# Weight preparation split over the first steps, and the calls of a step reordered, in a Mamba-2 block kernel

## The chip, the cores and the metric

The kernel runs on 1 core of one Trainium2 chip. The metric is the device time of one launch in microseconds. Three timed runs of the kernel before took 2693.52, 2696.63 and 2696.76 us, so its time is the median, 2696.63 us. The engines are named as in the profile: PE is TensorE (PEld its weight loads), DVE is VectorE, ACT is ScalarE, POOL is GpSimd, and SP is SyncE, which here only issues DMAs.

## The reference

One block of a Mamba-2 style network over 8 images of 256 channels and 64 x 64 pixels, all in float32:

```python
mu = mean(x, axis=1); var = mean((x - mu) ** 2, axis=1)
xn = (x - mu) * rsqrt(var + 1e-05) * ln_w + ln_b            # layer norm over the channels
zxbcdt = einsum('bchw,dc->bdhw', xn, in_proj_w)              # 1160 outputs: z 512, xBC 640, dt 8
xBC = silu(depthwise_conv3x3(xBC, conv_w) + conv_b)          # xs 512, B 64, C 64
dt = softplus(dt + dt_bias); A = -exp(A_log)                 # 8 heads of 64 channels
Acs = cumsum(dt * A)                                         # along the 4096 tokens, chunked
Y_diag = einsum('cln,csn,hcls,cshp->clhp', C, B, exp(Acs_l - Acs_s) masked, xs * dt)
Y_off  = C @ (state carried from the chunks before) * exp(Acs)
y = Y_diag + Y_off + D * xs
y = y * silu(z); y = y * rsqrt(mean(y * y) + 1e-05) * rms_w
out = x + einsum('bld,cd->blc', y, out_proj_w)
```

## The kernel before

The 64 groups of 512 tokens (8 lines of an image, 8 groups to an image) pass through a software pipeline. A step `t` of the pipeline works on several groups at once: the layer norm of groups t+2 and t+1, the input projections and the 3 x 3 convolution of group t, the decays of group t-1, the attention-like part of group t-2 in four chunks of 128 tokens, and the output projection and store of group t-3. Each engine has its own list of calls for a step, written by hand in a function `step(t)`, and runs it strictly in order; engines meet only over semaphores. `steps` (L93) runs the lists: some steps written out, a hardware loop of 7 turns with 8 steps each (`Fori`), and the last steps written out again. So each compute engine has a branch back once in eight steps; SP is unrolled.

What the work of a step is, by function: `mean` (L375) and `var` (L384) multiply by a matrix of 1/256 into the bank m_ps; `center` (L895), `square`, `rstd_of` (L620), `norm` and `xn_upper`/`xn_lower` make xn as two float16 halves. `project_u(t, m)` (L393) makes five blocks of 128 channels: blocks 0 to 2 go to u_ps and are convolved on DVE (`convolve`, L996, nine taps each, L1020), blocks 3 and 4 go to a_ps, ACT multiplies each tap (`taps`, L770) and POOL adds them (`add_taps`, L1208). `project_z` (L419), `project_dt` and `project_out` (L460) are the other projections. The chunk work is `exponents` (L475: one matmul into the single bank d_ps), `exps` (L670, ACT), `masked` (L945, DVE), `off` (L516), `off_scale`, `diag` (L531, L535), `sum_y`, `state` (L550), `new_state`, `g_and_b` (L489, L490), `small`, `x_turn` (L504), `x_tokens`, `x_skip`; then `gate`, `normalise`, `y_upper`, `y_rest`, and SP's transposing DMA `turn_y`.

Five PSUM banks or pairs are shared by several users in turn. M_USES and A_USES list the users of m_ps and a_ps in order, and `bank_free` waits for the reader of the user before. So the second half of project_out waits until `rstd_of` has read the variance.

Before the first step all weights are prepared, on DVE: they are scaled so that they fill the float16 range and split in two halves. The largest entry is found with reductions over the partitions' rows (L843), a transpose and a matmul with ones on PE (L370, L372). The raw weights lie in the room of `z`. Also made there: the constant rows of sum_s and sum_q (L860, L864), which turn running sums into exponents, and skip_w. PE, ACT and POOL wait for the semaphore w_scaled before their first step.

## Time and profile before

| What | Value |
|---|---|
| Median of the timed runs | 2696.63 us |
| The profiled execution, its span | 2698.98 us, 2697.2 us |
| Granted PE clock, mean | 0.987 |
| PE busy | 2576.4 us, 96% |
| DVE busy | 2553.7 us, 95% |
| ACT busy | 2409.5 us, 89% |
| POOL busy | 2453.0 us, 91% |
| DMA engines, mean over the span | 66 GB/s |

The busy shares are of the span. The ends of PE's matmuls are modelled, so the start of the next group of matmuls is the better measure of how long one took. The span is about 1.8 us shorter than the execution's own time. In the profile's 40 slices of 67 us each, every engine stands at 0.4 or less in the first, at 0.8 or more in all others but the last, and at 0.3 to 0.7 in the last. A stretch of the steady middle is one step for every 39.57 us.

### The profile page before, as it was taken

Reading aid. Unit: us, or ns where it says so; the run is one execution under the profiler, and the core shown is the slowest. Engines: PE = TensorE matmul, PEld = TensorE weight load, DVE = VectorE, ACT = ScalarE, POOL = GpSimd, SP = SyncE. Lnnn points to the kernel's source line nnn. Section 1 sums busy time; section 2 is a strip of 40 time slices with the busy share of each in tenths; the row PEclk is TensorE's granted clock in tenths of the full one; section 3 lists DMA queues with packets and bytes.
Section 4 is the critical chain, followed back from the end, with each engine's and each line's share of the span. In section 5 each row is a group of like instructions: output and inputs, shape, how many; then the busy total and the mean of one; then the engine's idle time right before and its main releaser. Section 6 shows DMA issues by size and latency. Waiting matters only on the chain.

```text
span 2697.2 us, 71670 instructions
## 1 busy us (share of the span) xinstructions
PE 2576.4 (96%) x22275; PEld 1538.8 (57%) x22275; DVE 2553.7 (95%) x4562; ACT 2409.5 (89%) x4456; POOL 2453.0 (91%) x2474
## 2 busy tenths in 40 slices
PE   2799999999999999999999999999999999999997
PEld 1356656656655656656655556655655555665654
DVE  4899999999999999999999999999999999999984
ACT  2799999989998999989999899998999999999984
POOL 2799999999999999999999899999999999999983
PEclk9799999999999999999999999999999999999998
DMA  1013222323322222322322322332322322322322
GB/s 57 9 35 79 69 62 73 76 56 73 77 66 62 71 64 69 81 51 73 78 66 60 74 65 66 81 65 59 75 70 58 81 63 61 81 65 57 73 65 72
DMA packets 349146, 177.85 MB, mean 66 GB/s; under 512 B 299313, under 2 KB 299313, under 8 KB 348593
## 3 DMA queue, kind: packets, MB, share of 16 engines
q1 hardware_dynamic: 348720, 172.77, 27.7%
q8 instruction: 195, 3.19, 0.5%
q14 instruction: 231, 1.88, 0.2%
HBM read 68.87 MB, written 33.55 MB: 38 GB/s over the span
## 4 chain that ended last, share of the span: by engine, by line
PE 71%; issue 9%; POOL 9%; DVE 8%; ACT 2%; DMA 0%; DVEq 0%; POOLq 0%; SPq 0%; ACTq 0%
PE m_ps L460 9%; PE y_ps L535 7%; PE u_ps L407 6%; PE y_ps L516 6%; PE a_ps L407 5%; PE m_ps L419 5%; POOL acc L1208 5%; PE y_ps L531 4%; PE a_ps L419 4%; PE s_ps L550 4%; DVE acc L1020 4%; PE d_ps L475 4%; PE m_ps L381 3%; PE t_ps L504 3%; PE s_ps L489 3%
## 5 line engine op out<-in xcount | busy, mean ns | idle before, releaser
L1208 POOL TENSOR_TENSOR acc<-acc,pr 128x504 f32<-128x504 f32 (+4 forms) x1104 | 1228.7, 1116 | 54.3 <-issue 10.0
L1020 DVE SCALAR_TENSOR_TENSOR acc<-u_ps,cw_sb,acc 128x504 f32<-128x504 f32 (+5 forms) x1656 | 1129.7, 688 | 8.4
L770 ACT ACTIVATE pr<-a_ps,cw_sb 128x504 f32<-128x504 f32 (+2 forms) x1024 | 665.0, 673 | 46.4 <-POOL acc L1208 42.4
L460 PE MATMUL m_ps<-ynt,wo_sb 128*128 128x512 f16 x1536 | 359.5, 385 | 34.4 <-issue 29.0
L670 ACT ACTIVATE d_ps<-d_ps 128x512 f32<-128x512 f32 x512 | 299.6, 585 | 66.4 <-PE d_ps L475 56.8
L945 DVE SCALAR_TENSOR_TENSOR em<-d_ps,gm_btok 128x512 f32<-128x512 f32 x512 | 346.1, 676 | 1.3 <-ACT d_ps L670 1.3
L1131 POOL TENSOR_TENSOR yb<-yb,z 128x512 f32<-128x512 f32 x256 | 326.6, 1276 | 18.8 <-DVE yb L962 18.8
L535 PE MATMUL y_ps<-xdt,em 128*64 128x64 f32 x8192 | 328.1, 222 | 0.0
L535 PEld LDWEIGHTS y_ps<-xdt,em 128*64 128x64 f32 x8192 | 311.7, 138 | 0.0
L407 PE MATMUL u_ps<-xn,w_sb 128*128 128x512 f16 x1152 | 285.2, 384 | 6.5 <-DVE acc L1020 6.5
L1131 POOL TENSOR_TENSOR xd<-xdt,dec 128x512 f32<-128x512 f32 x256 | 267.8, 1046 | 25.4 <-DVE xdt L919 24.3
L460 PEld LDWEIGHTS m_ps<-ynt,wo_sb 128*128 128x128 f16 x1536 | 150.3, 99 | 224.8 <-issue 43.9
L516 PE MATMUL y_ps<-st,ct 128*128 128x256 f32 x992 | 255.2, 380 | 1.8 <-DVE st L978 1.3
L531 PE MATMUL y_ps<-skip_w,xs 128*64 128x128 f32 x2048 | 214.2, 286 | 6.3 <-DVE yb L954 5.9
L407 PEld LDWEIGHTS u_ps<-xn,w_sb 128*128 128x128 f16 x1152 | 113.9, 99 | 161.0 <-issue 42.3
L1131 POOL TENSOR_TENSOR yb<-yb,dx 128x256 f32<-128x256 f32 x256 | 187.5, 733 | 19.3 <-DVE yb L954 19.3
L475 PE MATMUL d_ps<-sum_q,sum_s 96*128 96x512 bf16 x512 | 196.8, 384 | 7.7 <-DVE em L945 7.5
L516 PEld LDWEIGHTS y_ps<-st,ct 128*128 128x128 f32 x992 | 178.8, 190 | 34.0 <-DVE st L978 1.7
L1131 POOL TENSOR_TENSOR sd<-st,dec 128x256 f32<-128x256 f32 x248 | 152.6, 615 | 46.6 <-DVE st L978 46.5
L419 PE MATMUL m_ps<-w_sb,xn 128*128 128x512 f16 x768 | 189.1, 382 | 3.2 <-ACT rstd L620 2.5
L407 PE MATMUL a_ps<-xn,w_sb 128*128 128x512 f16 x768 | 188.6, 382 | 1.6 <-ACT pr L770 1.5
L1131 POOL TENSOR_TENSOR xc<-xc,rstd 128x1024 f32<-128x1024 f32 x64 | 151.2, 2363 | 42.1 <-ACT rstd L622 42.1
(134 smaller groups left out, 5278.3 us busy)
## 6 DMA issues: line engine op xcount, KB each, us to landing
xb<-in_x SPq DMA_DIRECT2D x64, 512.0 KB, 4.5
xr<-in_x SPq DMA_DIRECT2D x64, 512.0 KB, 4.1
out<-xr SPq DMA_DIRECT2D x64, 512.0 KB, 3.5
sum_s<-pieces SPq DMA_DIRECT2D x768, 2.0 KB
sum_q<-pieces SPq DMA_DIRECT2D x384, 4.0 KB, 1.7
ynt<-yh SPq DMA_TRANSPOSE x256, 3.2
z<-in_w_in SPq DMA_DIRECT2D x1, 1160.0 KB, 5.3
z<-in_w_out SPq DMA_DIRECT2D x1, 512.0 KB, 5.8
```

The lines of the kernel that those rows point to most:

```text
L407: last = pe.matmul(dst, w_sb[:, a, k, DINNER + m * P:DINNER + (m + 1) * P], xn[:, t.j % 4, b, k, :], start=i + k == 0, stop=i == len(SPLIT ...
L419: last = pe.matmul(dst[:, 0, :], xn[:, n.j % 4, b, k, c * P:(c + 1) * P], w_sb[:, a, k, 0:DINNER], start=i + k == 0, stop=i == len(SPLIT) ...
L460: last = pe.matmul(m_ps[:, 0, :], wo_sb[:, a, k, m * P:(m + 1) * P], ynt[:, n.j % 2, b, k, :], start=i + k == 0, stop=i == len(SPLIT) - 1 ...
L475: pe.matmul(d_ps[:, 0, :], sum_s[0:SROWS, n.j % 2, tok], sum_q[0:SROWS, k, j * HH:(j + 1) * HH, :].rearrange("p h q -> p (h q)"), start=Tr ...
L516: last = pe.matmul(y_ps[:, 0, i * HALF:(i + 1) * HALF], ct[:, i, n.j % 2, k * P:(k + 1) * P], s, start=True, stop=True)
L531: pe.matmul(y_ps[q:q + P // 2, 0, j * P:(j + 1) * P], xs[:, n.j % 2, j, k * P + q:k * P + q + P // 2], skip_w[:, j, :], start=True, stop=F ...
L535: last = pe.matmul(y_ps[q:q + P // 2, 0, h * HD:(h + 1) * HD], em[:, k % 2, h, q:q + P // 2], xdt[:, k % 2, h * HD:(h + 1) * HD], start=no ...
L770: last = act.activation(pr[:, add % NPR, r:r + nr, u0:u1], src[:, r:r + nr, u0:u1], ACT.Copy, scale=w)
L945: dve.scalar_tensor_tensor(em[:, k % 2, 4 * j:4 * j + 4, :], heads(d_ps[:, 0, :], h=4), 1.0, gm[:, k % 2, :].unsqueeze(1).to_broadcast([P, ...
L1020: last = dve.scalar_tensor_tensor(dst, src[:, r:r + nr, u0:u1], w, dst, ALU.mult, ALU.add)
L1131: pool.tensor_tensor(out_, a, b, op).then_inc(sem[name], 1)
L1208: last = pool.tensor_tensor(dst, dst, pr[:, q % NPR, r:r + nr, u0:u1], ALU.add)
```

## The change

It does three things.

**Weights in two parts.** The preparation becomes two functions that DVE calls inside its steps. `weights_in`, in step -1 after the centering of group 0, scales and splits the input weights, the layer-norm weights and the convolution weights and releases w_in_ready. `weights_out`, in step 1 after the fourth tap of group 1, does the output weights, sum_s, sum_q and skip_w and releases w_out_ready. The transposes of the largest entries move on PE into `largest`, called in the same two steps, and use y_ps instead of m_ps.

**Waits.** PE, ACT and POOL no longer wait for all weights at their start. PE's first projection waits for w_in_ready, ACT's first `xn_upper` for the scaled layer-norm weights, ACT's first `silu_z` and SP's first placing of sums for w_out_ready. SP loads only the input side first (six transfers), then images, and the other five transfers two steps later.

**Order.** Every engine's list of calls is written in another order. On PE the step now starts at `off(t, 0)`; the calls from project_out's first half to the variance stand at the end of the step before. Their number and shape are the same. The written-out steps before the loop start one earlier, those behind it end one earlier.

```diff
-            pe.wait_ge(w_scaled, 2)
+            def largest(t):
+                if t.known in (FIRST, FIRST + 2):
...
+                    pe.wait_ge(w_peak, 9 if late else 4)
+                    pe.transpose(y_ps[0:n, 0, 0:P], peak[:, 2, lo:lo + n], ident[:]).then_inc(w_peak_moved, 1)
+                    pe.wait_ge(w_peak, 11 if late else 6)
+                    pe.matmul(y_ps[:, 0, 0:n], ones[0:n, :], peaks[0:n, 1:1 + n],
+                              start=True, stop=True).then_inc(w_peak_moved, 1)
...
             def step(t):                                      # PE
-                project_out(t - 1, 0)
-                x_turn(t, 0)
                 off(t, 0)
-                exponents(t, 0, 0)
-                var(t - 1)
-                project_u(t, 0)
+                state(t, 0)
                 project_out(t - 1, 1)
                 exponents(t, 0, 1)
+                largest(t - 1)
                 diag(t, 0)
...
                 state(t, 1)
+                x_turn(t, 2)
+                exponents(t, 1, 1)
                 project_u(t, 3)
+                off(t, 2)
+                project_dt(t)
+                exponents(t, 2, 0)
                 g_and_b(t, 2)
+                diag(t, 2)
                 state(t, 2)
+                exponents(t, 2, 1)
                 decays(t)
...
+                project_out(t, 0)
+                exponents(t + 1, 0, 0)
+                x_turn(t + 1, 0)
+                project_u(t + 1, 0)
+                var(t)
...
             def step(t):                                      # ACT
+                rms_of(t, 0)
+                exps(t, 0, 0)
+                taps(t - 1, 12, 13)
+                normalise(t, -1)
+                taps(t - 1, 13, 14)
+                y_upper(t, -1)
                 rstd_of(t - 1)
...
+            def halves(raw, dst, scale, step):                # DVE
+                dve.tensor_scalar(raw, raw, scale, None, ALU.mult).then_inc(w_step, 1)
+                dve.wait_ge(w_step, step)
+                dve.tensor_copy(dst[:, 0], raw).then_inc(w_step, 1)
+                dve.wait_ge(w_step, step + 1)
+                dve.tensor_tensor(dst[:, 1], raw, dst[:, 0], ALU.subtract).then_inc(w_step, 1)
+            def weights_in(t):
+                if t.known != FIRST:
+                    return
+                dve.wait_ge(in_loaded, 16 * 6)
...
+                halves(w_raw, w_sb, wscale[:, 1, 0:1], 4)
...
+                dve.nop().then_inc(w_in_ready, 1)
+            def weights_out(t):
+                if t.known != FIRST + 2:
+                    return
+                dve.wait_ge(w_loaded, 16 * 5)
...
+                halves(wo_raw, wo_sb, wscale[:, 1, 2:3], 11)
...
+                dve.nop().then_inc(w_out_ready, 1)
...
-            pool.wait_ge(w_loaded, 16 * 11)
-            pool.wait_ge(w_scaled, 2)
```

First place, PE from its first instruction. `peak` and `peaks` hold the largest entries, xb is a loaded group, sq its squares. Before:

```order
L370 MATMUL m_ps<-ident,peak 3x128
L372 MATMUL m_ps<-peaks,ones 128x3
L381 MATMUL m_ps<-xb,mean_w 128x512 x2
L390 MATMUL m_ps<-sq,mean_w 128x512 x2
L381 MATMUL m_ps<-xb,mean_w 128x512 x2
L390 MATMUL m_ps<-sq,mean_w 128x512 x2
L407 MATMUL u_ps<-xn,w_sb 128x512 x12
L407 MATMUL a_ps<-xn,w_sb 128x512 x6
```

and now:

```order
L400 MATMUL m_ps<-xb,mean_w 128x512 x2
L409 MATMUL m_ps<-sq,mean_w 128x512 x2
L389 MATMUL y_ps<-ident,peak 2x128
L391 MATMUL y_ps<-peaks,ones 128x2
L400 MATMUL m_ps<-xb,mean_w 128x512 x2
L428 MATMUL u_ps<-xn,w_sb 128x512 x6
L409 MATMUL m_ps<-sq,mean_w 128x512 x2
L428 MATMUL u_ps<-xn,w_sb 128x512 x6
```

The mean and variance of group 0 stand ahead of the largest entries, and the first projection ahead of the variance of group 1.

Second place, DVE in step 1. L1061 and L1070 are taps of the convolution (L1011 and L1020 before), L911 to L868 the output weights. Before, these taps stood without anything between them:

```order
L1011 TENSOR_SCALAR acc<-u_ps,cw_sb,cb_sb 128x512
L1020 SCALAR_TENSOR_TENSOR acc<-u_ps,cw_sb,acc 128x512
L1020 SCALAR_TENSOR_TENSOR acc<-u_ps,cw_sb,acc 128x8x63 x2
L1020 SCALAR_TENSOR_TENSOR acc<-u_ps,cw_sb,acc 128x512
L1020 SCALAR_TENSOR_TENSOR acc<-u_ps,cw_sb,acc 128x8x63 x4
```

and now:

```order
L1061 TENSOR_SCALAR acc<-u_ps,cw_sb,cb_sb 128x512
L1070 SCALAR_TENSOR_TENSOR acc<-u_ps,cw_sb,acc 128x512
L1070 SCALAR_TENSOR_TENSOR acc<-u_ps,cw_sb,acc 128x8x63 x2
L911 TENSOR_SCALAR z<-z,rms_sb 128x256 x4
L915 TENSOR_REDUCE peak<-z 128x1 x2
L917 SCALAR_TENSOR_TENSOR peak<-peak 128x1
L857 TENSOR_REDUCE peaks<-y_ps 1x1
L859 TENSOR_SCALAR peaks<-ident,peaks 1x1
L861 TENSOR_SCALAR wscale<-y_ps 128x1
L921 RECIPROCAL wscale<-wscale 128x1
```

The output weights now stand between the fourth and the fifth tap of group 1; behind the rows shown follow their three passes, the tables and the skip weights.

Third place, PE around the entry of the loop (the branch at L96), which is also where each turn of it begins. Before:

```order
L475 MATMUL d_ps<-sum_q,sum_s 128x512
L504 MATMUL t_ps<-ident,xs 128x128 x4
L407 MATMUL a_ps<-xn,w_sb 128x512 x6
L96 UNCONDITIONAL_BRANCH
L96 ISA
L283 ISA
L460 MATMUL m_ps<-ynt,wo_sb 128x512 x12
```

and now:

```order
L496 MATMUL d_ps<-sum_q,sum_s 128x512
L525 MATMUL t_ps<-ident,xs 128x128 x4
L428 MATMUL u_ps<-xn,w_sb 128x512 x6
L409 MATMUL m_ps<-sq,mean_w 128x512 x2
L96 UNCONDITIONAL_BRANCH
L96 ISA
L537 MATMUL y_ps<-st,ct 128x256 x2
L565 REGISTER_ALU
L568 REGISTER_ALU
L571 MATMUL s_ps<-xd,gm_btok 64x256 x2
L286 ISA
L481 MATMUL m_ps<-ynt,wo_sb 128x512 x12
```

The branch has moved behind the variance (L409), and `state` (L571) follows `off` (L537) there.

## Rows read from the trace of the kernel before

**Rows 1.** Windows: stretch; us (instructions) busy of PE, PEld, DVE, ACT, POOL; clock; DMA

```profile
986.42:1308.58 322.16, 317.72 (x2785) 191.26 (x2784) 315.28 (x566) 299.72 (x557) 305.22 (x307) 1.00 0.29 68
...
1026.16:1105.30 79.14, 79.14 (x698) 47.85 (x697) 78.26 (x138) 74.85 (x140) 75.58 (x75) 1.00 0.30 73
...
1145.14:1229.45 84.31, 80.04 (x697) 47.67 (x696) 80.19 (x149) 75.00 (x140) 78.14 (x85) 1.00 0.29 64
...
60.93:119.41 58.48, 38.94 (x153) 15.85 (x152) 49.55 (x72) 39.92 (x67) 46.14 (x41) 0.74 0.01 1
```

**Rows 2.** Waits around one loop edge (1181 to 1201): us, times, longest

```profile
PE m_ps L460 <- issue: 3.1, 1, 3.1
...
PE m_ps L460 <- ACT rstd L620: 0.8, 1, 0.8
```

**Rows 3.** Timeline of the start: start us, us, engine, line, operation

```profile
6.21 0.65 SPq L301 DMA_DIRECT2D xb<-in_x  x1
...
18.96 0.16 DVE L846 SCALAR_TENSOR_TENSOR peak<-peak 128x2 f32<-128x2 f32 x1
...
21.14 3.25 DVE L864 TENSOR_SCALAR sum_q<-before_pair,picks 128x512 bf16<-128x512 f32 x8
...
24.30 0.15 DVE L867 TENSOR_SCALAR wscale<-m_ps 128x3 f32<-128x3 f32 x1
...
25.23 1.43 DVE L879 TENSOR_SCALAR z<-z,wscale 128x2320 f32<-128x2320 f32 x1
...
30.58 0.75 DVE L879 TENSOR_SCALAR z<-z,wscale 128x1024 f32<-128x1024 f32 x1
...
34.19 3.78 PE L381 MATMUL m_ps<-xb,mean_w 128*128 128x512 f32 x4 [13.26 <-DVEq L893]
...
38.00 1.22 DVE L900 TENSOR_TENSOR xc<-xb,m_ps 128x1024 f32<-128x1024 f32 x1 [3.93 <-PE m_ps L381]
...
52.55 1.22 DVE L900 TENSOR_TENSOR xc<-xb,m_ps 128x1024 f32<-128x1024 f32 x1 [13.33 <-POOL xn L1131]
...
60.93 0.81 DVE L1011 TENSOR_SCALAR acc<-u_ps,cw_sb,cb_sb 128x512 f32<-128x512 f32 x1 [7.16 <-PE u_ps L407]
```

**Rows 4.** Source view of the image loads, landing

```profile
DMA to landing us min/median/max: 3.8/4.5/6.2
```

**Rows 5.** Source view of L843, the reductions: ns min/median/max

```profile
L843 DVE TENSOR_REDUCE peak<-z x4: 1208/1884/2560, 11.6 to 17.7; 128x1 f32<-128x2320 f32 x2, 128x1 f32<-128x1024 f32 x2
```

**Rows 6.** Source view of L828, the scalings by rms_w

```profile
L828 DVE TENSOR_SCALAR z<-z,rms_sb x4: 333/627/784, 9.1 to 10.9; 128x256 f32<-128x256 f32 x4
```

**Rows 7.** Source view of L1123, GpSimd's last selects

```profile
L1123 POOL TENSOR_SCALAR_AFFINE_SELECT pairs<-pairs x1: 755/755/755, 9.3 to 9.3; 128x128 f32<-128x128 f32 x1
```

**Rows 8.** Timeline of PE in one ordinary step

```profile
1084.45 1.03 PE L516 MATMUL y_ps<-st,ct 128*128 128x256 f32 x4
1085.31 0.60 PE L504 MATMUL t_ps<-ident,xs 128*128 128x128 f32 x4
...
1087.11 0.87 PE L535 MATMUL y_ps<-xdt,em 128*64 128x64 f32 x24
1087.81 0.60 PE L550 MATMUL s_ps<-xd,gm_btok 128*64 128x256 f32 x4
...
1095.06 0.87 PE L535 MATMUL y_ps<-xdt,em 128*64 128x64 f32 x24
1095.86 0.49 PE L489 MATMUL s_ps<-ct,bt 128*128 128x128 f32 x2
...
1096.29 0.38 PE L475 MATMUL d_ps<-sum_q,sum_s 96*128 96x512 bf16 x1
...
1097.81 1.03 PE L516 MATMUL y_ps<-st,ct 128*128 128x256 f32 x4
1098.77 0.65 PE L550 MATMUL s_ps<-xd,gm_btok 128*64 128x256 f32 x4
1099.35 0.39 PE L475 MATMUL d_ps<-sum_q,sum_s 96*128 96x512 bf16 x1
```

More of the change, by code:

```diff
@@ L93, in steps @@
 def steps(eng, body):
-    for j in range(FIRST - 1, J0):
+    for j in range(FIRST - 2, J0):
         body(At(j, 0))
@@ L98, in steps @@
             body(At(j, i))
-    for j in range(J0, J0 + LAST - (J0 + GPB * LOOPS) + 3):
+    for j in range(J0, J0 + LAST - (J0 + GPB * LOOPS) + 2):
         body(At(j, LOOPS))
 def unrolled(body):
-    for j in range(FIRST - 2, LAST + 3):
+    for j in range(FIRST - 1, LAST + 5):
         body(At(j, 0))
@@ L313, in place @@
                     sp.wait_ge(sem[ready], count(ready, n))
+                    if n.known == 0:
+                        sp.wait_ge(w_out_ready, 1)
                     sp.wait_ge(sem["d_done"], count("d_done", n - 1, 3))
@@ L346, in step @@
             def step(t):
[L347 to L359 removed]
+                place_last(t - 2, 0)
+                place(t - 3, 2)
+                store(t - 3)
+                load(t - 2)
+                turn_y(t - 2, 0)
+                place_last(t - 2, 2)
+                turn_y(t - 3, 3)
+                place_last(t - 2, 1)
+                turn_y(t - 2, 1)
+                turn_y(t - 2, 2)
+                constants(t - 3)
+                load_residual(t - 3)
+                place(t - 2, 0)
+                place(t - 2, 1)
             unrolled(step)
@@ L366, in _ @@
         def _(pe):
-            pe.wait_ge(const_ready, CONSTS)
-            pe.wait_ge(w_loaded, 16 * 11)
-            pe.wait_ge(w_peak, 6)
-            pe.transpose(m_ps[0:3, 0, 0:P], peak[:, 2, :], ident[:]).then_inc(w_peak_moved, 1)
-            pe.wait_ge(w_peak, 8)
-            pe.matmul(m_ps[:, 0, 0:3], ones[0:3, :], peaks[0:3, 1:4], start=True, stop=True).then_inc(w_peak_moved, 1)
-            pe.wait_ge(w_scaled, 2)
+            pe.wait_ge(const_ready, 1)
+            def largest(t):
+                if t.known in (FIRST, FIRST + 2):
+                    late = t.known - FIRST > 0
+                    lo, n = (2, 1) if late else (0, 2)
+                    if not late:
+                        pe.wait_ge(const_ready, CONSTS)
+                    pe.wait_ge(w_peak, 9 if late else 4)
[3 more added lines that the diff above has]
+                              start=True, stop=True).then_inc(w_peak_moved, 1)
             def mean(t):
@@ L566, in step @@
                 project_u(t, 1)
-                state(t, 0)
                 project_z(t, 2)
```

314 lines of the change are left out of this document (152 added, 162 removed).

## The prediction, made before the changed kernel ran

> **What bounds the kernel now.** I read the busy shares first, then stretches of whole steps, then the waits around one place that stands out, and last the first 60 us in order of time. TensorE is busy for 96% of the span and VectorE for 95%, so two engines may set the pace. A stretch of two ordinary steps settles which: in 79.14 us TensorE is busy for all 79.14 and VectorE for 78.26 [rows 1]. A step takes 39.57 us, TensorE never waits in it, and VectorE has 0.44 us a step to spare. The eight steps of one image take 322.16 us, not 8 x 39.57 = 316.6. Most of the 5.6 us is lost in the two steps that hold the loop's back edge: 84.31 us where two others take 79.14, so 5.17 us [rows 1]. The waits there name it: TensorE stands 3.1 us at its own branch (an "issue" wait before L460) and 0.8 us more because ScalarE, late from its own branch, has not read the variance bank (L620) [rows 2].
>
> The rest is the start. Nothing but weight preparation happens until 34.19, when TensorE takes the first mean; the second group is centered at 52.55 and the first convolution tap runs at 60.93 [rows 3]. From there to 119.41 VectorE is busy 49.55 of 58.48 us and GpSimd 46.14 [rows 1]; the 16 tap additions of a group, one after the other on GpSimd, and the layer norm behind them set the pace, not VectorE.
>
> **The start, part by part.** The anchor is the centering of group 1 (52.55 before), since the first ScalarE taps wait for group 1's layer norm in both orders. What is its time now?
> The first image load is issued at 6.21 behind eleven small transfers [rows 3]; five leave, at about 0.5 us each (an estimate from eleven within 6.2), so it is issued at about 3.8. It lands 3.8 to 6.2 later [rows 4], at 7.6 to 10; I take 9.5, since it lands behind the input weights. Mean: 34.19 to 38.00, so 3.8 [rows 3], center starts at 13.3. From one center to the next the layer norm alone needs 52.55 - 38.00 = 14.55 [rows 3], so 27.9 if nothing else holds it. The weights do: VectorE starts on them after the first center, at 14.6. Small scalings 0.3; two of the four reductions, the long ones, 2 x 2.56 [rows 5], to 20.0; the two trips over TensorE about 2.0, an estimate (the reductions had ended at 18.96 and the table fill that follows the second operand of the trips started at 21.14 [rows 3]); wscale to the scaled layer-norm weights 25.23 - 24.30 = 0.9 [rows 3], to 23; the three passes over w_raw 30.58 - 25.23 = 5.35 [rows 3], two small scalings 0.4: 28.8. So group 1 is centered at about 29, limited by the input weights, against 52.55: 23.5 us earlier. ScalarE and GpSimd no longer wait for weights at all, but their first work is the layer norm, so that is inside this number.
> One more gain goes to VectorE alone: projection 0 now stands ahead of the second variance on TensorE, so convolution starts some 2.5 us after the anchor and not 60.93 - 52.55 = 8.4 after it [rows 3], 6 us of lead.
>
> What is moved, not removed: the output weights, the tables and the skip weights. Their VectorE time before was four scalings 2.5 (4 x the median 0.63) [rows 6], the two short reductions 2 x 1.21 = 2.4 [rows 5], the tables 3.2 from 21.14 to 24.30 [rows 3] and some 0.9 for the two small steps ahead of them, three passes over wo_raw 5.35 x 1024/2320 = 2.4, skip weights 0.5, and a second trip over TensorE of 2.0, the last two estimates: 13.9, call it 14 us, now after the fourth tap of group 1. What covers it: the 6 us lead and VectorE's idle time between 60.93 and 119.41, 58.48 - 49.55 = 8.9 [rows 1], 14.9 in all. It just fits. TensorE stands at the second transpose meanwhile, ahead of projections 1 and 3 of group 1; these were needed only when ScalarE had finished group 2's layer norm, some 7 us later, so that costs nothing unless VectorE is late. The SP queue passes five loads behind image load 2, some 35 us before they are used: nothing. The group-0 waits on w_out_ready fall in step 2, after all of it.
>
> The row that speaks against a free ride is L828: four equal scalings of SBUF data took 0.33 at best and 0.78 at worst [rows 6], and the 0.78 ran beside GpSimd's selects at L1123, 0.76 each [rows 7]; the quickest had GpSimd idle. GpSimd was idle for the rest of the old preparation; now it adds taps beside it. Priced by these rows: 0.45 for each such piece that meets GpSimd. In the input part one pass of 2.58 meets GpSimd's last layer-norm piece, about 2 us on the anchor. In the output part eighteen pieces (4 scalings, 3 passes, 1 + 8 tables, 2 skips) meet tap additions about half the time, since GpSimd is in its layer norm then: 9 x 0.45 = 4, of which I charge 3.5. Start: -23.5 + 2 + 3.5 = -18. Bounds: -23.5 with no meeting; the other end is the second rival.
>
> **The ordinary step.** The same instructions run in another cyclic order, so what can change is TensorE's changeovers, VectorE's stalls and the loop's edge. Changeovers, read as start to start: the row after `off` comes 0.86 later, but 0.96 where it is `state` (L550) [rows 8]; a diagonal's last part takes 0.80 before anything else and 0.70 before `state` [rows 8]. Before, `state` stood three times behind an `off` or a projection and once behind a diagonal; now once behind an `off` and three times behind a diagonal. 2 x 0.1 + 2 x 0.1 = 0.4: TensorE's step is 39.57 - 0.4 = 39.17. VectorE's is 39.13 busy plus gaps of 0.1 or so, so the step can fall to about 39.27: -0.3. In the three steps of an image where a ring of lines wraps or the loop turns, VectorE has more pieces and I give nothing for this. Five steps x 0.3 = 1.5 an image.
> The edge: the 3.1 of TensorE stays, wherever its branch stands. The 0.8 should go: ScalarE now turns before the first exponentials of the step, while TensorE still has turns, a projection and the variance (3.4 us) and its own branch ahead, so the bank is read in time. -0.8 an image. Together 2.3 an image, and 58 ordinary steps are 7.25 images: -16.7. Bounds: VectorE's 315.28 an image plus a branch of its own (1.5) is 316.8, at most -5.4 an image, -39; no reason excludes a loss, since every chain through one bank has less room than before (fourth rival); nearest to the rows is the middle.
> The end: the last group's output still follows its last transposed store in the same order, 0 (2 either way, an estimate).
>
> Sum: the profiled run's 2698.98 (span 2697.2 and 1.8 around it) - 18 - 16.7 = 2664.3; the median of the timed runs lies 2.35 below that run, so 2662.
>
> **Rivals.** (A) The steps do not shorten: VectorE, with 0.44 us to spare, and the rigid chains take back all that the changeovers give. For it: the stretch with 78.26 of 79.14 [rows 1]. Against: nothing waited for VectorE there. 2696.6 - 18 = 2678.6.
> (B) VectorE and GpSimd take turns through the whole output part: each of eighteen pieces waits for an addition of 1.1 to 1.25 us. The part then lasts some 14 + 18 x 0.7 = 27 us instead of 14, its cover is 14.9, so 12 come through, with 1 more of the anchor's: start -11, steps as forecast. 2696.6 - 11 - 16.7 = 2669.
> The Trainium skill's page "SBUF — State Buffer", section "Who interferes with whom", says that such a VectorE operation and a GpSimd one never share the port pair: whichever starts first blocks the other for its whole length. By that rule every piece pays, which is (B); L828's 0.33 against 0.78 agrees with it in kind. By the rows alone half of them meet and the start is -18.
> (C) Slower: the exponent chain. d_ps is one bank: exponent matmul, ScalarE's exponential, VectorE's mask, next matmul. The closest two stood 99.35 - 96.29 = 3.06 apart with no wait [rows 8]; now chunk 2's two stand state 0.58 + diag 1.42 + transposes 0.45 + 0.22 = 2.7 apart, while the chain unloaded takes about 1.8 (an estimate: 0.4 to ScalarE, 0.6 there, 0.7 on VectorE) and each of the two may be 0.7 into another piece: up to 3.2. If this and its neighbours cost more than 0.4 + 18/58 = 0.7 us a step, the kernel is slower. At 1.0: (1.0 - 0.4) x 58 = +35, -18: 2713.
> (D) A wait of about 0.7 a step cancels the start: no change.
>
> **How the numbers follow.** Forecast 45%, A 22%, B 16%, C 12%, D 5%. 0.2% (5.4 us) is what a measurement of this kernel can tell from no change. Forecast, A and B are all faster: 0.83; same 0.05; slower 0.12. The likeliest case by itself runs from 2648 (start -23.5, steps -25) to 2674. The range takes in A and B and most of the unpriced waits: 2642 to 2692; C and half of D are left out.
>
> **What would show it.** Right: center of group 1 at 28 to 32 us; first tap on VectorE 2 to 3 us behind; silu of group 0 (L730) 16 to 20 us earlier than before; two ordinary steps in 78.4 to 78.7 us; no ScalarE wait on TensorE after the branch. Wrong: VectorE's output part lasting over 20 us (B), TensorE busy below its stretch in an ordinary step with waits for L945's counterpart (C), or step lengths of 39.57 (A). A first center much later than 14 us would mean that the image load is slow beside the weights.

## The result, and the profile after

| | before | changed |
|---|---|---|
| Median of the timed runs (range) | 2696.59 us (2693.52 to 2698.08) | 2702.07 us (2696.95 to 2707.08) |
| Ratio, 95% interval | | 1.0020 (1.0014 to 1.0027) |
| Span and mean granted clock of the profiled run | 2697.2 us, 0.987 | 2701.1 us, 0.981 |

The forecast was 2662, faster. The kernel became 0.2% slower, outside the range. The span is cut here at the first matmul of `project_out(t, 0)` of groups 0, 8, 56 and 63, read from TensorE's timeline:

| stretch | before | changed | difference |
|---|---|---|---|
| start of the span to the first output projection | 181.55 | 169.55 | -12.0 |
| first eight steps (no branch in them) | 318.42 | 316.32 | -2.1 |
| six images, a branch in each | 1935.94 | 1954.38 | +18.4 |
| last seven steps | 248.48 | 247.84 | -0.6 |
| from there to the end | 12.8 | 13.0 | +0.2 |

The sum is +3.9, as the spans say. The start gains two thirds of what was forecast, the plain steps gain, and the six images with a branch lose it all. (One reading of the profile before has to be put right: in its second slice of 67 us TensorE, ScalarE and GpSimd stand at 0.7, so the slow start reaches beyond the first slice.) The windows of the changed kernel (stretch; us, instructions; clock; DMA), from one first output projection to another, answer to [rows 1]:

```profile
811.20:899.92 88.72, 81.88 (x699) 49.16 (x697) 80.40 (x148) 74.99 (x140) 78.16 (x85) 0.96 0.28 63
978.22:1057.05 78.83, 78.12 (x699) 48.12 (x696) 78.47 (x141) 74.69 (x142) 75.61 (x76) 1.00 0.32 68
1136.17:1226.58 90.41, 82.98 (x699) 49.27 (x697) 80.41 (x148) 74.88 (x140) 78.16 (x85) 0.94 0.27 62
```

The middle row is two plain steps: TensorE's busy time fell from the 79.14 of [rows 1] to 78.12 with one matmul record more. The outer rows are two steps with the branch: 88.72 and 90.41 us against 84.31 in [rows 1], and two things differ. TensorE idles 7 us, and the granted clock is 0.96 and 0.94. Its waits in the last of these windows (us, times, longest), which answer to [rows 2]:

```profile
PE d_ps L496 <- DVE em L995: 3.2, 3, 2.6
PE s_ps L571 <- issue: 2.1, 1, 2.1
PE y_ps L537 <- issue: 1.2, 1, 1.2
PE y_ps L552 <- DVE yb L1004: 1.0, 1, 1.0
```

The 0.8 us for ScalarE's `rstd` has gone, as forecast. The 3.1 of TensorE's own branch is now 1.2 and 2.1. New is the first row: 2.6 us in which TensorE waits for VectorE's mask `em`; the wait for `yb` in the last row was 0.4 before. VectorE's timeline there says why:

```profile
1172.29 0.72 DVE L1070 SCALAR_TENSOR_TENSOR acc<-u_ps,cw_sb,acc 128x504 f32<-128x504 f32 x1
1175.62 1.22 DVE L948 TENSOR_TENSOR xc<-xb,m_ps 128x1024 f32<-128x1024 f32 x1 [2.61 <-issue]
1176.76 0.68 DVE L995 SCALAR_TENSOR_TENSOR em<-d_ps,gm_btok 128x512 f32<-128x512 f32 x1
```

VectorE stands 2.61 us at its branch, waiting for nothing the profile shows, then centers, then masks. Before, it stood 1.47 us, and the mask was in front of the branch:

```profile
1181.98 0.67 DVE L945 SCALAR_TENSOR_TENSOR em<-d_ps,gm_btok 128x512 f32<-128x512 f32 x1
1184.12 1.22 DVE L900 TENSOR_TENSOR xc<-xb,m_ps 128x1024 f32<-128x1024 f32 x1 [1.47 <-issue]
```

TensorE behind these pauses, changed kernel (start, us, [idle before]):

```profile
1177.50 0.61 PE L496 MATMUL d_ps<-sum_q,sum_s 96*128 96x512 bf16 x1 [2.61 <-DVE em L995]
1177.90 2.76 PE L428 MATMUL a_ps<-xn,w_sb 128*128 128x512 f16 x6
...
1188.50 1.10 PE L537 MATMUL y_ps<-st,ct 128*128 128x256 f32 x4 [1.20 <-issue]
1191.69 1.12 PE L571 MATMUL s_ps<-xd,gm_btok 128*64 128x256 f32 x4 [2.09 <-issue]
1192.74 5.19 PE L481 MATMUL m_ps<-ynt,wo_sb 128*128 128x512 f16 x12
```

In a plain step the six matmuls of a projection take 1.46 us, here 2.76; the twelve of L481 take 5.19, and 2.76 in the same place before. The windows show the clock: the changed kernel first, then before.

```profile
1178.00:1182.00 4.00, 4.00 (x16) 1.91 (x15) 4.00 (x9) 2.32 (x8) 3.39 (x4) 0.67 0.01 1
1192.00:1198.00 6.00, 6.00 (x17) 1.79 (x13) 0.59 (x2) 0.00 (x0) 5.77 (x7) 0.53 0.02 4
```

```profile
1190.00:1196.00 6.00, 6.00 (x27) 3.08 (x24) 4.71 (x11) 2.21 (x5) 5.76 (x7) 1.00 0.03 7
```

After its pauses TensorE runs at the lower of its two levels (1.2 GHz, not 2.4) for some microseconds. The trace has twelve such stretches in the six pairs of the changed kernel, two at every edge, and three in those of the kernel before. Over the six pairs the mean granted clock is 0.956 changed and 0.990 before.

The start, VectorE's timeline of the changed kernel, which answers to [rows 3]:

```profile
11.92 1.22 DVE L948 TENSOR_TENSOR xc<-xb,m_ps 128x1024 f32<-128x1024 f32 x1 [11.92 <-PE m_ps L400]
...
25.05 4.45 DVE L868 TENSOR_TENSOR w_sb<-z,w_sb 128x2320 f16<-128x2320 f32 x1
...
29.95 1.22 DVE L948 TENSOR_TENSOR xc<-xb,m_ps 128x1024 f32<-128x1024 f32 x1 [0.21 <-DVE a_sb L902]
...
58.16 2.42 DVE L911 TENSOR_SCALAR z<-z,rms_sb 128x256 f32<-128x256 f32 x4
60.62 2.35 DVE L915 TENSOR_REDUCE peak<-z 128x1 f32<-128x1024 f32 x2
...
69.08 2.67 DVE L931 TENSOR_SCALAR sum_s<-pairs,picks 128x1024 bf16<-128x1024 f32 x1
71.67 6.09 DVE L935 TENSOR_SCALAR sum_q<-before_pair,picks 128x512 bf16<-128x512 f32 x8
77.68 0.47 DVE L938 TENSOR_SCALAR skip_w<-ident,dskc_sb 128x128 f32<-128x128 f32 x2
78.29 3.86 DVE L1070 SCALAR_TENSOR_TENSOR acc<-u_ps,cw_sb,acc 128x512 f32<-128x512 f32 x5
```

Group 1 is centered at 29.95 (52.55 before). The output part lasts from 58.16 to 78.15: 20.0 us, not 14. Its table fills take 2.67 + 6.09; the eight of `sum_q` took 3.25 in [rows 3], and `sum_s` 0.75 before:

```profile
20.47 0.75 DVE L860 TENSOR_SCALAR sum_s<-pairs,picks 128x1024 bf16<-128x1024 f32 x1
```

TensorE, meanwhile and behind it, by windows:

```profile
58.16:78.15 19.99, 6.80 (x39) 3.09 (x39) 18.61 (x29) 7.11 (x10) 14.67 (x12) 0.59 0.00 1
78.15:111.01 32.86, 19.60 (x74) 9.32 (x74) 26.97 (x38) 18.91 (x33) 18.67 (x17) 0.79 0.06 17
```

It is busy 6.80 of 20 us, at 0.59 of its clock, and VectorE 18.61.

### The profile page after: what moved, and what is told of

Same layout as the page of the kernel before. It is cut to its first block and busy times, and to the rows that moved or that the text cites. A ratio compares the mean times of both kernels' runs of the same rounds, so it can differ in the third digit from the quotient of the medians.

```text
span 2701.1 us, 71680 instructions
## 1 busy us (share of the span) xinstructions
PE 2548.1 (94%) x22278; PEld 1552.0 (57%) x22278; DVE 2565.5 (95%) x4567; ACT 2396.0 (89%) x4455; POOL 2461.7 (91%) x2474
## 5 line engine op out<-in xcount | busy, mean ns | idle before, releaser
L1070 DVE SCALAR_TENSOR_TENSOR acc<-u_ps,cw_sb,acc 128x504 f32<-128x504 f32 (+5 forms) x1656 | 1136.7, 692 | 12.8
L481 PE MATMUL m_ps<-ynt,wo_sb 128*128 128x512 f16 x1536 | 368.8, 392 | 14.0 <-issue 11.9
L481 PEld LDWEIGHTS m_ps<-ynt,wo_sb 128*128 128x128 f16 x1536 | 148.2, 100 | 205.9 <-issue 56.8
L537 PE MATMUL y_ps<-st,ct 128*128 128x256 f32 x992 | 255.9, 380 | 8.9 <-issue 6.8
L728 ACT ACTIVATE t_ps<-yb,rms 128x512 f32<-128x512 f32 x256 | 177.5, 693 | 62.3 <-DVE dx L976 40.3
L537 PEld LDWEIGHTS y_ps<-st,ct 128*128 128x128 f32 x992 | 182.6, 190 | 70.7 <-issue 37.4
L440 PE MATMUL a_ps<-w_sb,xn 128*128 128x512 f16 x768 | 186.7, 379 | 2.3 <-ACT pr L796 2.3
```

Of the source, the lines that this page charges most:

```text
L440: last = pe.matmul(dst[:, 0, :], xn[:, n.j % 4, b, k, c * P:(c + 1) * P], w_sb[:, a, k, 0:DINNER], start=i + k == 0, stop=i == len(SPLIT) ...
L481: last = pe.matmul(m_ps[:, 0, :], wo_sb[:, a, k, m * P:(m + 1) * P], ynt[:, n.j % 2, b, k, :], start=i + k == 0, stop=i == len(SPLIT) - 1 ...
L537: last = pe.matmul(y_ps[:, 0, i * HALF:(i + 1) * HALF], ct[:, i, n.j % 2, k * P:(k + 1) * P], s, start=True, stop=True)
L1070: last = dve.scalar_tensor_tensor(dst, src[:, r:r + nr, u0:u1], w, dst, ALU.mult, ALU.add)
```

## The experiments

All ratios are to the kernel before, run on the same chip. The runs were spread over five chips, on which the kernel before has medians of 2695.7 to 2697.2 us, so a difference in microseconds between two rows is good to about 1.5. One table for all of them, over the six pairs of steps that hold the branch: how long VectorE and GpSimd stand at their branch (a GpSimd stand below 1.2 is what shows beyond another wait), the mean length of a pair, TensorE's idle time in it, the mean granted clock. The lengths and stands are read from the timelines, the clock from the trace's clock record without rounding (the recorded expectations use 0.953 for the changed kernel, a mean of figures with two decimals). b_all to s_tables are explained further down.

| kernel | VectorE | GpSimd | pair | idle | clock | median | ratio, 95% |
|---|---|---|---|---|---|---|---|
| before | 1.5 to 1.8 | 1.5 to 1.8 | 84.8 | 3.9 | 0.990 | 2696.6 | |
| changed | 2.6 to 3.0 | 1.7 to 2.1 | 89.6 | 7.3 | 0.956 | 2702.1 | 1.0020 (1.0014, 1.0027) |
| e1 | hidden | 1.6 to 2.8 | 88.2 | 6.9 | 0.968 | 2693.9 | 0.9988 (0.9979, 0.9998) |
| e2 | 1.3 to 1.6 | 1.4 to 1.7 | 85.4 | 4.6 | 0.990 | 2703.2 | 1.0022 (1.0013, 1.0032) |
| e3 | 1.8 to 2.1 | under 1.2 | 86.1 | 6.5 | 0.990 | 2690.1 | 0.9970 (0.9961, 0.9980) |
| e4 | 1.5 to 1.8 | 1.5 to 1.8 | 85.7 | 4.0 | 0.980 | 2699.0 | 1.0006 (0.9997, 1.0016) |
| before, no loop | none | none | 80.6 | 0.5 | 1.000 | 2672.2 | 0.9912 (0.9895, 0.9928) |
| order, no loop | none | none | 80.6 | 2.1 | 1.000 | 2668.9 | 0.9900 (0.9884, 0.9917) |
| changed, no loop | none | none | 80.5 | 2.1 | 1.000 | 2662.6 | 0.9871 (0.9855, 0.9888) |
| p_dve | 2.6 to 2.8 | 1.7 to 1.9 | 89.0 | 7.4 | 0.962 | 2701.1 | 1.0018 (1.0009, 1.0028) |
| b_all | 3.4 to 3.6 | 2.6 to 2.8 | 89.9 | 8.6 | 0.953 | 2704.3 | 1.0025 (1.0015, 1.0035) |
| b_tensor | 2.6 to 2.8 | 1.7 to 1.9 | 87.5 | 7.0 | 0.974 | 2691.3 | 0.9974 (0.9965, 0.9984) |
| b_gpsimd | 1.9 to 2.2 | under 1.2 | 87.3 | 6.6 | 0.974 | 2695.4 | 0.9994 (0.9984, 1.0004) |
| g_apart_branches | 2.5 to 2.9 | under 1.2 | 88.9 | 8.3 | 0.965 | 2698.6 | 1.0004 (0.9995, 1.0014) |
| g_apart_tensor | 1.9 to 2.1 | under 1.2 | 86.3 | 5.8 | 0.970 | 2686.6 | 0.9959 (0.9945, 0.9973) |
| g_code | 1.8 to 2.0 | under 1.2 | 87.8 | 6.8 | 0.968 | 2695.8 | 0.9993 (0.9984, 1.0003) |
| g_best | 1.9 to 2.0 | under 1.2 | 86.4 | 6.1 | 0.974 | 2674.9 | 0.9914 (0.9898, 0.9931) |
| s_tables, no loop | none | none | 80.5 | 2.1 | 1.000 | 2650.8 | 0.9830 (0.9814, 0.9846) |

A pair is its own work (80.1 us in the old order, 78.5 in the new: pair less idle, without a loop), plus the idle time, plus (1 - clock) x pair. Changed: 78.5 + 7.3 + 3.9 = 89.7 for 89.6 measured; before 80.1 + 3.9 + 0.8 = 84.8; e3 78.5 + 6.5 + 0.9 = 85.9 for 86.1. The worst are b_all and g_apart_branches, 1.4 and 1.0 over. So against before the changed pair gives 1.6, loses 3.4 to pauses and 3.1 to the clock.

**e1: VectorE's branch behind the mask** (the changed kernel otherwise)

```diff
-                center(t - 1)
-                masked(t - 1, 3, 0)
                 convolve(t - 1, 18, 19)
...
                 convolve(t, 17, 18)
+                center(t)
+                masked(t, 3, 0)
```

> The changed kernel; only the place of VectorE's branch in its list moves: center and masked(3,0), the first two calls of a turn, become the last two of the turn before. The order of VectorE's instructions stays. Theory T: the two steps around the loop's edge take 89.8 us instead of 84.3 because TensorE's exponents(3,1) waits 2.6 us for a mask that stands behind VectorE's branch, and the clock falls after it. Then the two steps fall by 4 to 6 us, seven turns, and the kernel takes 2660 to 2675. Rival R1 (the new order is packed so tightly that any disturbance costs this much) and rival R2 (TensorE's own branch now splits off from state and costs more there): 2695 to 2705.

It gave 8 us, not 27 to 42; that is a little less time than R1 and R2 allowed (2695 to 2705), too. The stand went from the mask to the next thing that TensorE needs: `PE s_ps L510 <- DVE st L1028`, 1.9 us.

**e2: the mask behind VectorE's branch, in the kernel before**

```diff
                 center(t - 1)
+                masked(t - 1, 3, 0)
...
-                masked(t, 3, 0)
```

> The kernel before; only masked(3,0) is moved from the last call of a VectorE step to the second of the next, behind center, as in the changed kernel. Theory T: 2.6 to 5 us more in each of seven turns, 2715 to 2732, with TensorE waiting some 2.5 us for L945 right behind the branch, ordinary steps 39.6 as before or a little longer. R1 and R2: within 5 us of 2697.

It costs 6.4 us where the theory had 19 or more and the rivals at most 5. TensorE does wait for the mask here, 1.4 to 1.8 us at each edge, but its own stand shrinks at the same time, and a pair is only 0.6 us longer: 3.5 us of the whole. VectorE's stand is 1.5 here and not 2.7. The other half lies in the plain steps, 39.73 instead of 39.64 each.

**e3 and e4: one half of the change each.** e3 has all five new `step` orders and the weights as before; e4 the split weights, in the old orders:

```diff
+                weights_in(t - 1)
...
-                convolve(t, 3, 5)
+                convolve(t, 3, 4)
+                weights_out(t - 1)
+                convolve(t, 4, 5)
```

> All weights prepared at the start as before, the calls of all engines in the new order. The start alone was worth some 20 us by the traces (center of group 1 at 29.95 instead of 52.55), so order alone should be 2702 + 20 = 2722 (2715 to 2727) by T, R1 and R2 alike. Rival R3 (the start gave nothing in the end, the split weights cost as much later): 2702.

> Weights in two parts as in the changed kernel, but the calls of all engines in the order of before. T, R1, R2: 2696.6 - 20 = 2677 (2672 to 2683), edges at 84.3 per two steps. R3: 2690 to 2697.

Both expectations fell. The order alone is faster by 6.7 us, the weights alone gain nothing, and together they are worse than either: what costs is neither half by itself. First output projection: 176.49 and 176.62, 5 us each. What e4 wins there its six images lose again: 1943.9 us instead of 1935.9, most of it in the pairs. In e3 the order costs TensorE 2.6 us of idle time a pair, but its clock stays at 0.990.

**No loop: every step written out**

```diff
-    for j in range(FIRST - 2, J0):
-        body(At(j, 0))
-    with eng.Fori(0, LOOPS) as i:
-        for j in range(J0, J0 + GPB):
-            body(At(j, i))
-    for j in range(J0, J0 + LAST - (J0 + GPB * LOOPS) + 2):
-        body(At(j, LOOPS))
+    for j in range(FIRST - 2, LAST + 2):
+        body(At(j, 0))
```

> The changed kernel with its 36 or so steps written out on every engine, so that no engine ever branches; the same instructions in the same order otherwise. Theory B (the loss sits at the branch of the loop, six times: an image with a branch in it takes 325.8 us from output projection to output projection, the first one, without, 316.5): six times 9.3 go, 2702 - 56 = 2646 us (2635 to 2660), no output projection is more than 41 us behind the one before it until the end, and the granted clock stays whole between 150 and 2650 us. Rival N (the later images are longer because an image is then stored and loaded beside them, or their planes are masked; the branch costs what the issue waits show, some 3 us, hidden in part): 2702 - 18 = 2684 or more, two steps in eight still at 42 us or more. Rival F (code that is written out has to be fetched all the same): the time is not below 2690.

> The kernel before, written out in the same way. Theory B: 322.8 us for an image with a branch against 318.6 for the first: 2697 - 25 = 2672 us (2662 to 2682), and the changed kernel without a loop is then 1.0% faster than this one, close to what was forecast for the two with a loop (1.3%). Rival N: 2685 or more, and the change stays without a gain (its kernel without a loop within 0.3% of this one). Rival F: no gain at all.

> Only the new order, with the weights of before, written out. It parts the start from the branch: with the loop, the order alone is 6.6 us faster than before, and the split weights on top of it cost 12. Theory B: 2690 - 6 x 5.7 = 2656 us, that is 8 to 12 us above the changed kernel without a loop (whose first output projection is 6.9 us earlier) and 14 to 18 below before without a loop. Rival S (the split of the weights costs time by itself, in the start or in what it leaves behind, loop or none): this kernel is the fastest of the three, by 5 us or more.

The branch costs the kernel before 24 us and the changed one 39. Without it the change is 9.6 us faster, in the direction forecast. That gain is the start's: the first output projection comes at 170.83 instead of 180.01, while an image takes 318.1 us instead of 318.5, so hardly anything of the 0.3 us a step is left when the steps are written out. No engine has an issue wait at the place where it branched: VectorE goes from L1065 at 1160.94 to L943 at 1161.60 with nothing between. The windows of the changed kernel without a loop, the plain steps and then a pair that held the branch:

```profile
966.69:1045.21 78.52, 78.05 (x698) 48.15 (x696) 78.13 (x140) 74.27 (x142) 75.19 (x75) 1.00 0.29 70
1124.84:1205.33 80.49, 78.46 (x699) 48.11 (x697) 79.86 (x148) 73.85 (x139) 77.41 (x85) 1.00 0.29 68
```

Theory B had 2672 for before (2672.2 measured), but 2646 and 2656 where 2662.6 and 2668.9 came, just outside its range for the changed kernel: written out, an image of the new order takes 318.0 us, not the 316.5 of the first image with a loop behind it; two of its steps are 39.6 to 39.7 instead of 39.1 to 39.2. That is 10 us over seven images and stays unexplained. Rivals N, F and S are out: the pair is as short as in the first image, all three kernels are far below 2690, and the split weights are 6.3 us better than the old ones.

The Trainium skill's page "Runtime: NRT & Kernel Launch", section "Instruction fetch mechanics", says that a taken branch to code outside the two pages at hand makes the engine wait for a fetch, while straight code is prefetched. The traces agree with both halves: stands of 1.0 to 3.9 us at a branch, none there when written out. The traces also hold the fetches, as DMA packets of the kind `instruction`: 195 + 230 on the page of the changed kernel, 180 + 146 on that of its version without a loop.

**p_dve: VectorE's code 32 instructions further on**

```diff
+            for _ in range(64):
+                dve.wait_ge(const_ready, 1)
             steps(dve, step)
```

> The changed kernel with 32 more instructions on VectorE right ahead of its loop that only wait for a semaphore long set (some 2 us once, in the start, where VectorE has time to spare at most places): nothing else moves, but the loop's code on VectorE lies 32 instructions further on. In the changed kernel VectorE stands 2.6 to 3.0 us at its branch, with the same body and the old weights 1.8 to 2.0, and before 1.5 to 1.8. Theory P (the place of the code sets it): the stand at the branch changes by more than 0.4 us at all six edges, and the time by more than 3 us. Rival C (it is two engines that fetch at the same moment, GpSimd's branch here 0.2 to 0.3 us behind VectorE's): it stays at 2.6 to 3.0 and the time within 0.1% of the changed kernel's 2702.

(Two of these waits go into one instruction.) Nothing moved, so the place of VectorE's own code is not the cause, within these 32 instructions.

**b: branches moved.** TensorE's back, in b_tensor and b_all:

```diff
+                project_out(t - 1, 0)
+                exponents(t, 0, 0)
+                x_turn(t, 0)
+                project_u(t, 0)
+                var(t - 1)
                 off(t, 0)
...
-                project_out(t, 0)
-                exponents(t + 1, 0, 0)
-                x_turn(t + 1, 0)
-                project_u(t + 1, 0)
-                var(t)
```

GpSimd's, in b_gpsimd:

```diff
-                add_taps(t - 1, 4, 6)
-                gate(t - 1, 3)
-                add_taps(t - 1, 6, 7)
-                decayed_x(t - 1, 3)
...
                 skip(t, 3)
+                add_taps(t, 4, 6)
+                gate(t, 3)
+                add_taps(t, 6, 7)
+                decayed_x(t, 3)
```

> The changed kernel with its own order, but the branch of the loop back between the calls where it stood before: on TensorE ahead of project_out(t - 1, 0), on ScalarE ahead of rstd_of, on VectorE between masked(t, 3, 0) and center (those two swapped as before); GpSimd's stays. Sum from the table over the six pairs of steps with a branch: the pair's own work 78.5 us, plus TensorE's idle time, plus what the clock takes (one minus the mean granted clock, times the pair). Changed kernel: 78.5 + 7.3 + 4.2 = 90 (89.6 measured). Theory M (where the four engines branch relative to each other makes the idle time and the drop of the clock): idle back to 4 to 5, clock 0.98 to 0.99, the pair 84 to 85.5, so 4 to 5.5 us less at each of six turns: 2702 - 29 = 2673 (2668 to 2680). Rival K (the closer exponent chain of the new order is what the branch hits, wherever it stands): idle stays above 6, time above 2690.

> The same for TensorE alone: its branch ahead of project_out(t - 1, 0), the other engines' left where the change has them. Theory M1 (TensorE's own stands, 1.2 us and a second one of 2.1 us some three us behind it, where it had one of 3.1 before): the pair's idle falls by 0 to 1, since the 2.6 us for VectorE's mask stay; time 2690 to 2702. Theory M2 (it is the sequence of several pauses close together that brings the clock down, so joining two of them is enough): clock at 0.98 or more in the pairs, time 2680 to 2688.

> The changed kernel with GpSimd's branch moved behind its first four calls (add_taps 4 to 6, gate, add_taps 6 to 7, decayed_x), so that it comes some 8 us behind VectorE's and not 1 us. Rival C of the run before (two engines that fetch code at the same moment hold each other up): VectorE's stand at its branch falls from 2.6 to 3.0 to 2.0 or less at each of the six, TensorE's wait for the mask from 2.6 to 2.0 or less, and the time by 4 to 15 us (2687 to 2698). Otherwise: VectorE's stand stays over 2.5 and the time within 0.15% of 2702, or above it, since GpSimd's stand then holds work that is needed sooner.

Theory M is dead: with the old places the new order is at its worst, 2704.3. The stands of VectorE and GpSimd begin 0.55 us apart there, and VectorE's is the longest of all:

```profile
DVE xc L948 <- issue: 3.5, 1, 3.5
```

It reaches TensorE through the sum of the state, `PE s_ps L510 <- DVE st L1028`, 3.1 us. Rival K's figures came (idle above 6, time above 2690), though what TensorE waits for is not the exponent chain. Rival C's figures came too, nearly: with GpSimd's branch away VectorE stands 1.9 to 2.2, in b_gpsimd's timeline

```profile
1169.34 0.72 DVE L1070 SCALAR_TENSOR_TENSOR acc<-u_ps,cw_sb,acc 128x504 f32<-128x504 f32 x1
1172.15 1.22 DVE L948 TENSOR_TENSOR xc<-xb,m_ps 128x1024 f32<-128x1024 f32 x1 [2.09 <-issue]
```

But b_gpsimd does not show that the distance did it. Moving the branch also moves GpSimd's loop 12 instructions further on (276 records ahead of it in the trace instead of 264), and g_code below gets the same gain from one instruction, with no branch moved.

b_tensor gave 10.8 us: TensorE's idle time hardly fell (7.0), its clock rose from 0.956 to 0.974. The time is M1's; the clock is not quite the 0.98 of M2, though most of the gain comes from it: (0.974 - 0.956) x 88 is 1.6 of the 2.1 us a turn.

**g: what was still open.** g_apart_branches is b_all with GpSimd's branch moved as in b_gpsimd; g_apart_tensor is b_tensor with it; g_code is one instruction more on GpSimd:

```diff
+            for _ in range(2):
+                pool.wait_ge(const_ready, 1)
             steps(pool, step)
```

> The changed order with TensorE's, ScalarE's and VectorE's branch back where they stood before (as in b_all_branches_back, 2704) and GpSimd's moved behind its first four calls. VectorE's stand was 3.5 us there, GpSimd's 2.7, half a microsecond apart. Theory O (stands that overlap lengthen each other, and every microsecond of VectorE's reaches TensorE, through the mask or through the sum of the state, since the new order has no slack behind its branch): VectorE's stand falls to 2.5 or less, TensorE's wait for it (L510) from 3.1 to 2 or less, the pair from 89.9 to 87 to 88.5, the time to 2686 to 2696. Rival Q (VectorE's stand is long at this place for a reason of its own): it stays over 3, time over 2698. Rival M (the places of before are good, GpSimd's alone was wrong): below 2680.

> The two moves that helped, together: TensorE's branch ahead of project_out(t - 1, 0) (alone 2691.3, that is 10.8 less) and GpSimd's behind its first four calls (alone 2695.4, 6.7 less). If they add up: 2684.5 (2681 to 2688), with VectorE's stand at 1.9 to 2.2 and the pair at 86. If both do the same thing (fewer half-clock stretches): 2689 or more.

> The changed kernel with one more waiting instruction on GpSimd right ahead of its loop, so that its loop begins at the same instruction as in the kernel with the new order and the old weights (there GpSimd stood under 1.0 us at its branch and VectorE 1.9; in the changed kernel 1.7 and 2.7). Theory P2 (the place of GpSimd's code sets how long it fetches, and so VectorE's stand): GpSimd under 1.2, VectorE 2.0 or less, time 2690 to 2696. Otherwise nothing moves: 2.6 to 3.0, and 2702 within 0.1%.

In g_apart_branches VectorE's stand fell by 0.8 us, the time by 5.6. That lies between the theories: the stand of 2.5 to 2.9 is neither O's 2.5 or less nor Q's over 3, and the time of 2698.6 is Q's. VectorE stands that long although the next branch of another engine, TensorE's, comes 6 us later. In g_apart_tensor the two moves nearly add up: 2686.6 where 2684.5 was the sum. g_code came out as theory P2 had it: with one waiting instruction ahead of GpSimd's loop, GpSimd's stand shrinks under 1.2 and VectorE's to 1.8 to 2.0, at all six turns, and 6.2 us are back.

```profile
DVE xc L948 <- issue: 1.8, 1, 1.8
PE d_ps L496 <- DVE em L995: 1.8, 1, 1.8
```

Splitting the weights left GpSimd one instruction fewer ahead of its loop than the same order with the old weights had (264 against 265 records in the traces). So half of the 3.5 us by which a changed pair is longer than one of e3 is an accident of where GpSimd's code lies. The other half is mostly clock (0.968 in g_code, 0.990 in e3) and stays open. Why this one place is bad is not settled: before, the loop's code began three instructions behind e3's place, and the stand was 1.5. The traces show what is different. In the 4.7 us behind VectorE's branch, from the record of the branch itself, the changed kernel has three instruction packets on queue 14 at each of the six edges, and g_code two, since one comes 0.3 us ahead of the branch. At the first edge, 521.3 to 526 of the changed kernel and 523.3 to 528 of g_code:

```profile
q14 instruction: 3, 0.02, 1.7%
```

```profile
q14 instruction: 2, 0.02, 1.2%
```

GpSimd's branch stands closer to VectorE's in g_code than in the changed kernel, 0.44 us behind it and not 0.75, and the stand is shorter all the same.

**The start.** The ten table instructions to the very beginning of VectorE's program, in the kernel without a loop; GpSimd's selects of `pairs` and `before_pair` right behind that of `ident`:

```diff
+            dve.wait_ge(const_ready, 8)
+            taken = PIECES * HEADS
+            dve.tensor_reduce(picks[:, 0:1], ident[:, taken:taken + PIECES], mybir.AxisListType.X, ALU.add).then_inc(sums_step, 1)
...
+            for h in range(HEADS):
+                dve.tensor_scalar(sum_q[:, :, h, :], before_pair[:].unsqueeze(1).to_broadcast([P, CH, P]),
+                                  picks[:, 1 + h:2 + h], None, ALU.subtract).then_inc(sums_step, 1)
             steps(dve, step)
```

> The changed kernel without a loop, and the ten instructions of VectorE that fill the tables of the exponents moved to the very start, where VectorE waits for the first image; GpSimd's two selects that they need stand right behind the identity's. In the changed kernel they run in the output part, with GpSimd adding taps beside them, and take 0.15 + 0.17 + 2.67 + 6.09 = 9.1 us, against 4.1 before with GpSimd idle. Theory G (the start's missing 6 us are these tables, run at twice their time in the engine that sets the pace of the start): the first output projection comes 7 to 9 us earlier than without the move (170.8 to about 162.5) and the time is 2662.6 - 8 = 2654.5 (2651 to 2658). Rival H (the start is set by GpSimd's tap additions or by TensorE at half its clock): under 3 us come through, 2660 or more.

> The two moves together and the tables filled at the very start: g_apart_tensor_back minus what the tables gave without a loop (11.8 us; 9.8 at the first output projection): 2684.5 - 10 = 2674 (2669 to 2679). If the loop takes the gain back (a later or earlier start shifts nothing at the branches, so it should not): within 3 us of g_apart_tensor_back.

s_tables: 2650.8 us (2650.05 to 2653.96), ratio 0.9830 (0.9814 to 0.9846): the fastest kernel of the study, and a little more than theory G had; rival H is out. The first output projection comes at 161.03 instead of 170.83. The medians differ by 11.8 us. The spans of the profiled runs differ by 13.5, of which 9.8 are that, and the last seven steps give another 3.3 (247.8 against 251.1), for which no run shows a cause. The timeline:

```profile
4.31 2.48 DVE L1128 TENSOR_SCALAR sum_s<-pairs,picks 128x1024 bf16<-128x1024 f32 x1
6.72 6.63 DVE L1132 TENSOR_SCALAR sum_q<-before_pair,picks 128x512 bf16<-128x512 f32 x8
13.27 1.21 DVE L931 TENSOR_TENSOR xc<-xb,m_ps 128x1024 f32<-128x1024 f32 x1
```

They are no cheaper there, with GpSimd at its memsets (2.48 + 6.63 us), but VectorE had nothing else to do: the first center moves by 1.5 us, and 9.1 leave the output part. g_best: with the loop, on top of g_apart_tensor, the same edit gives 2674.87 us (ratio 0.9914, 0.9898 to 0.9931), 11.7 less than without it and inside the 2669 to 2679 expected.

## Why the prediction was wrong

- **The anchor** (-23.5 + 2) was right: 52.55 to 29.95, 22.6 earlier, with the price of the one pass that meets GpSimd in it (L868 4.45 against the 2.58 before). First tap 2.7 us behind, at 32.64; first center at 11.92.
- **"What covers it ... It just fits"** failed. The output part was 20.0 us, not 14 with 3.5 of meetings: sum_s and the eight sum_q took 8.8 where they had taken 4.0, and the small L917 1.06. And the 14.9 us of cover did not exist: as far as the tables show it, the part displaced other work one to one, since 9.1 us out of it moved the first output projection by 9.8. TensorE stood 10.3 us at the second transpose, and its clock was 0.59 (58 to 78) and 0.79 (78 to 111), a term I had not in the sum; no run shows what it cost by itself. The silu of group 0 came 11.7 us earlier (at 104.41, from 116.1), not 16 to 20; the first output projection 12.0. That is what rival B priced (-11), though not by its mechanism: only some pieces waited, the median sum_q piece took 0.476 and the longest 1.49. B's sum is also off by itself: 12 us that come through, with 2 + 1 on the anchor, make -23.5 + 15 = -8.5, not -11.
- **The ordinary step** (-0.3) was right for the kernel with its loop: in the six images with a branch, two of the five ordinary steps fell from 79.2 to 78.4 us, 0.38 a step, and the last step ahead of the next edge grew from 39.85 to 40.05. The changeover behind a diagonal is the 0.70 that was forecast for `state`, where [rows 8] has 0.80 before `g_and_b` (L489):

```profile
1092.55 0.87 PE L556 MATMUL y_ps<-xdt,em 128*64 128x64 f32 x24
1093.25 0.60 PE L571 MATMUL s_ps<-xd,gm_btok 128*64 128x256 f32 x4
```

  Rivals A and C are out; the closer exponent chain cost 0.2 us a step. Written out, two of these steps are 0.5 longer and the gain is nearly gone, which stays unexplained.
- **The edge** (-0.8 an image) was wrong by 5.6 us a turn, and this alone turned the sign: a pair grew by 4.8. (The sum also counted it 7.25 times, where six turns branch: 1 us.) "The 3.1 of TensorE stays, wherever its branch stands" held: 1.2 and 2.1 in two pieces. What failed is the half sentence that gave VectorE's branch "1.5" as a bound only. I had its row, and did not ask what stands behind it: in the new order the next thing is a mask for which TensorE waits, so the stand lies on the path. It was also no constant: 1.5 before, 2.7 now, 3.5 in b_all, 1.9 in g_code. And the changed kernel's pauses are followed by microseconds at 1.2 GHz, at every edge, which nearly doubled the price: 3.4 us of pauses, 3.1 of clock a turn.
- No rival was this. The nearest was (C), slower, in which an engine waits at each of 58 steps; it was six turns at 5 us.

Forecast and result differ by 40 us: start 6, edge 34 (6 x 5.6). The rest is within a microsecond or two.

## What to carry to other kernels

In these kernels the loop's branch made each engine stand still for 1 to 4 us. Rotating a step's calls moves that, so ask for each engine what stands behind its branch and who waits for that, or write the steps out where it can be done. How long the stand is depends here on things that the source does not show, down to one instruction ahead of the loop, so it has to be measured and not carried over from the old order. Work moved from an idle start to beside a running pipeline costs its time in the engine that sets the pace, at the price it has there (6.09 us for what took 3.25); idle shares in a later stretch are no cover unless they lie where the work goes. A part that depends on no input belongs into the wait for the first load.

## What the runs showed of the hardware

- VectorE's stand at a branch is what is left of a longer time. From the branch's own record in the trace to VectorE's next work it takes 3.0 to 3.5 us in before, e2, e3, e4, g_code and g_apart_tensor, 3.3 to 3.6 in b_gpsimd, 3.6 to 3.9 in g_apart_branches, 4.0 to 4.4 in changed, p_dve and b_tensor, 4.2 to 4.5 in e1, and 4.4 to 4.6 in b_all. VectorE still has work queued when the branch is recorded, 1.6 us in before, 1.4 in changed and 1.05 in b_all and g_apart_branches, and the stand is the rest. That is why before has the shortest stand, and part of why b_all has the longest.
- How close two engines branch does not decide it. GpSimd's branch record comes 0.2 us ahead of VectorE's in b_all and 0.75 behind in changed (both long), but 0.44 behind in e3 and g_code (both short) and 1.0 behind in before (short). In b_gpsimd it is GpSimd and ScalarE that branch 0.2 us apart, and ScalarE stands at most 1.6 us, where it is 1.4 in b_tensor.
- One instruction more ahead of GpSimd's loop took 0.8 us from VectorE's stand and 6.2 us from the kernel; 32 more on VectorE did nothing.
- TensorE has a second issue wait some 3 us behind its branch (1.1 to 2.1 us, at `state`), in the kernels whose branch stands ahead of `off`; the old order and b_tensor do not show it.
- e3 and the changed kernel idle nearly alike (6.5 and 7.3 us a pair), and one has a mean clock of 0.990, the other 0.956: two stretches at 1.2 GHz in six pairs against twelve. The idle time alone does not say which it will be, since g_apart_tensor idles 5.8 us at 0.970, and the split weights in the old order have 0.980 with idle time like before's (4.0). This was not settled.
